# A joint query product, a VectorE ending and other fills in a four-layer attention and feed-forward kernel

**Trace summary.** How to read it: one execution, slowest core, us unless ns; L and a number is a source line. 1 busy time by engine, 2 the same in 40 slices (tenths; PEclk the granted TensorE clock), 3 DMA queues, 4 the chain that set the end, 5 groups by cost and what they waited for, 6 DMA issues and landing times. The chain is left out here.

```text
span 542.4 us, 10439 instructions; the slowest of 8 cores (537.1 to 542.4 us)
## 1 busy us (share of the span) xinstructions
PE 473.4 (87%) x4004; PEld 271.0 (50%) x4004; DVE 329.6 (61%) x734; ACT 309.5 (57%) x497; POOL 311.4 (57%) x239
## 2 busy tenths in 40 slices
PE   7789999869878999999998958896978999998585
PEld 5445554528323555555554546543654555545363
DVE  4698878159658465656564237424646888881473
ACT  5777898733513454545444415335657778997553
POOL 4899688317001877787778820030447997893034
PEclk8999999955569999999999968556979999999699
DMA  6200032050010000000000000001010000321000
GB/s 140 92 2 3 22 86 75 8 123 1 0 40 0 1 1 1 1 0 2 1 0 2 1 12 1 1 1 44 1 46 17 2 3 27 99 79 34 2 1 10
DMA packets 10108, 13.34 MB, mean 25 GB/s; under 512 B 3382, under 2 KB 5569, under 8 KB 9931
## 3 DMA queue, kind: packets, MB, share of 16 engines
q1 hardware_dynamic: 9899, 12.27, 8.5%
q10 hardware_dynamic: 160, 0.41, 0.3%
HBM read 12.54 MB, written 0.13 MB: 23 GB/s over the span
## 5 line engine op out<-in xcount | busy, mean ns | idle before, releaser
L750 DVE TENSOR_REDUCE a_mx<-a_ps_m 128x1 f32<-128x512 f32 x192 | 122.6, 685 | 27.9 <-PE a_ps_m L509 27.0
L637 ACT ACTIVATE a_prob<-a_ps_s 128x1024 f32<-128x1024 f32 (+1 forms) x112 | 105.2, 959 | 24.3 <-PE a_ps_s L466 20.6
L1428 DVE TENSOR_REDUCE a_mx<-a_ps_m 128x1 f32<-128x400 f32 (+1 forms) x128 | 68.9, 570 | 41.2 <-PE a_ps_m L1297 39.9
L1364 ACT ACTIVATE a_prob<-a_ps_s 128x1024 f32<-128x1024 f32 (+1 forms) x56 | 53.5, 960 | 51.7 <-PE a_ps_s L1274 51.5
L1502 POOL TENSOR_TENSOR a_sum_w<-a_sum_w,a_prob 128x1024 f32<-128x1024 f32 x32 | 75.3, 2352 | 8.7 <-ACT a_prob L1364 4.9
L509 PE MATMUL a_ps_m<-a_k,a_q 128*128 128x512 f16 (+1 forms) x256 | 70.2, 338 | 1.4 <-DVE a_mx L750 1.4
L466 PE MATMUL a_ps_s<-a_q,a_k 128*128 128x512 f16 (+1 forms) x208 | 63.2, 381 | 1.2 <-ACT a_q L669 0.7
L486 PE MATMUL a_ps_o<-a_prob,a_v 128*9 128x128 f32 (+1 forms) x1664 | 54.5, 273 | 0.0
L486 PEld LDWEIGHTS a_ps_o<-a_prob,a_v 128*9 128x9 f32 (+1 forms) x1664 | 40.7, 90 | 16.6 <-issue 16.2
L1286 PE MATMUL a_ps_o<-a_prob,ctx_v 128*64 128x256 f32 (+1 forms) x416 | 48.7, 383 | 0.0
L1498 POOL TENSOR_TENSOR a_sum_w<-a_prob 128x1024 f32<-128x1024 f32 x8 | 18.8, 2346 | 49.1 <-ACT a_prob L1364 49.1
(11 more groups left out here) (386 smaller groups left out, 823.8 us busy)
## 6 DMA issues: line engine op xcount, KB each, us to landing
a_raw_w<-in_f_wg SPq DMA_DIRECT2D x7, 256.0 KB, 5.0
a_raw_w<-in_f_wu SPq DMA_DIRECT2D x7, 256.0 KB, 3.1
a_raw_w<-in_f_wd SPq DMA_DIRECT2D x7, 256.0 KB, 3.1
weights<-in_f_we SPq DMA_DIRECT2D x1, 512.0 KB
weights<-in_a_wq SPq DMA_DIRECT2D x1, 512.0 KB, 4.9
weights<-in_a_wo SPq DMA_DIRECT2D x1, 512.0 KB, 8.0
weights<-in_f_w SPq DMA_DIRECT2D x2, 256.0 KB, 2.9
ctx_v<-in_ctxV SPq DMA_DIRECT2D x1, 416.0 KB, 5.7
```

The lines of the kernel that those rows point to most:

```text
L637: nc.scalar.activation(prob[0:n, m % PB, 0:width], op["slot"][0:n, 0:width], ACT.Exp).then_inc(ex, 1)
L750: nc.vector.reduce_max(mx[:, op["par"], op["j"], op["piece"]:op["piece"] + 1], bank[:, 0:n], AX.X).then_inc(mr, 1)
L1364: nc.scalar.activation(prob[0:n, m % PB, 0:width], ps_s[m % SB][0:n, 0:width], ACT.Exp).then_inc(ex, 1)
L1428: nc.vector.reduce_max(mx[:, op["q"], op["j"], op["piece"]:op["piece"] + 1], ps_m[(op["count"]["mm"] - 1) % MB][:, 0:n], AX.X).then_inc(mr, 1)
```

**Starting point.**

| what | value |
|---|---|
| time, median of 3 | 543.54 us |
| the profiled execution's own time | 544.23 us |
| its span, slowest core (core 1) | 542.4 us |
| spans of the 8 cores | 537.1 to 542.4 us |
| mean granted TensorE clock of the cores | 0.886 to 0.906 |
| busy in the span: TensorE, VectorE, ScalarE, GpSimd | 87%, 61%, 57%, 57% |
| sixteen-head attention on core 1 | 151 to 321 us |
| convolution part | 321.7 to 339.5 us |
| single-head attention | 341 to 370 us |
| one VectorE add of two 128x256 f32 tiles | 0.43 us |
| ScalarE's copy of a pair's queries, 128x512 | 0.60 us |

**Computes.**

```python
# layer 1 attention: 16 heads
qh = (q @ Wq).reshape(B, N, 16, 64); kh = (kv @ Wk)...; vh = (kv @ Wv)...
scores = einsum('bhnd,bhmd->bhnm', qh, kh) * 64 ** -0.5
out = einsum('bhnm,bhmd->bhnd', softmax(scores), vh) ... @ Wo + bo
# layer 1 feed-forward
h = bit_linear(layernorm(x), w1)            # 8-bit rows, ternary weights
h = silu(depthwise_conv1d(h, conv_w, conv_b))
x = x + bit_linear(h, w2)
# layer 2 attention: one head of 128
q, k, v = query @ Wq + bq, key @ Wk + bk, value @ Wv + bv
out = einsum('bqk,bke->bqe', softmax(einsum('bqe,bke->bqk', q, k)), v)
```

**Change tried.** In the sixteen-head attention the folded query weights are held once instead of twice, and one product makes the queries of both heads of a pair, one head in partitions 0 to 63 and the other in 64 to 127. ScalarE copies each half out and then copies it once more into the other half's partitions; VectorE makes the low part in two subtractions. For the last pair the sum of the exponentials beyond the third chunk goes to VectorE (TS), and the column sums (TN) and output products (TO) use banks of their own, the output product one head at a time. In the convolution part there are 8 fills in place of 7, and the Silu table is loaded ahead of the diagonal matrices. In the single-head attention the counts of fills change, and the product that spreads the output bias is moved from behind Q1 to a place behind the maximum products (XM).

```diff
@@ wide_attention
-        PAUSE = {"F": 2, "Q1": 1, "Q2": 3}
+        PAUSE = {"F": 3, "Q1": 1, "Q2": 2}
...
-        timed.append((-LEAD, dict(kind="X")))
+        timed += [(-LEAD - 0.2, dict(kind="XM")), (-LEAD, dict(kind="X"))]
...
+                if k == "XM":
+                    for q in range(QT):
+                        r = nc.tensor.matmul(ps_x[:, q * D:(q + 1) * D], g.ones[0:1, :], bo[:, :], start=True, stop=True)
+                    r.then_inc(bo_mm, 1)
                 if k in PAUSE or k == "M":
-                    fill_pause(nc, g, ps_s[0], PAUSE.get(k, 2 if op.get("first") else (op["count"]["mm"] + 1) % 2))
+                    fill_pause(nc, g, ps_s[0], PAUSE.get(k, 2 if op.get("first") else 1))
...
-                    if k == "Q1":
-                        for q in range(QT):
-                            r = nc.tensor.matmul(ps_x[:, q * D:(q + 1) * D], g.ones[0:1, :], bo[:, :], start=True, stop=True)
-                        r.then_inc(bo_mm, 1)
@@ folded_attention
-            timed += [(window - 3, q1), (window - 2.9, dict(kind="Q1D", **f)), (base - LEAD - 0.1, dict(kind="MF", **f)), (base - LEAD + 0.2, q2)]
+            timed += [(window - 3, q1), (window - 1.9, dict(kind="Q1D", **f)), (base - LEAD - 0.1, dict(kind="MF", **f)), (base - LEAD + 0.2, q2)]
...
-            timed += [(base + KT - 0.35, dict(kind="A", **f)), (base + KT + 3.2, dict(kind="N", **f)), (base + KT + 11.2, dict(kind="O", **f))]
+            timed.append((base + KT - 0.35, dict(kind="A", **f)))
+            if s < G - 1:
+                timed += [(base + KT + 3.2, dict(kind="N", **f)), (base + KT + 11.2, dict(kind="O", **f))]
+            else:
+                timed += [(base + after, dict(kind="TS", step=i, **f)) for i, after in enumerate((6.7, 6.8, 10.6, 10.65, 10.7))]
+                timed += [(base + KT + 1, dict(kind="TN", **f)), (base + KT + 2, dict(kind="TO", **f))]
...
+                elif k == "TN":
+                    pe.wait_ge(tail_sum, 5)
+                    pe.wait_ge(mr, at(op, "mr"))
+                    for q in range(QT):
+                        for j in range(HG):
+                            c0 = j * S + q * P
+                            r = nc.tensor.matmul(ps_m[0][:, q * HG + j:q * HG + j + 1], total[:, op["par"], c0:c0 + P], g.ones[:, 0:1], start=True, stop=True)
+                    r.then_inc(mj, 1)
+                elif k == "TO":
+                    pe.wait_ge(mf, at(op, "mf"))
+                    pe.wait_ge(ac, op["s"] + 1)
+                    for j in range(HG):
+                        part = slice(DC * j, DC * j + DC)
+                        for q in range(QT):
+                            r = nc.tensor.matmul((ps_w, ps_m[1])[j][:, q * D:(q + 1) * D], acc[part, op["par"], q * P:(q + 1) * P],
+                                                 wvo[part, op["s"], j, :], start=True, stop=True)
+                    r.then_inc(mj, 1)
...
-                        for j in range(HG):
-                            r = nc.tensor.matmul(ps_w[:, j * S:(j + 1) * S], wqk[:, op["s"] * HG + j, :, :].rearrange("p k c -> p (k c)"),
-                                                 g.xnT[:, 0, :], start=True, stop=True)
+                        heads = wqk[:, op["s"] * HG:(op["s"] + 1) * HG, :].rearrange("p j c -> p (j c)")
+                        r = nc.tensor.matmul(ps_w[:, 0:S], heads, g.xnT[:, 0, :], start=True, stop=True)
...
-                    nc.scalar.activation(q_a[:, op["par4"], :], ps_w[:, 0:N], ACT.Copy).then_inc(qc, 1)
+                    for j in range(HG):
+                        part, cols = slice(DC * j, DC * j + DC), slice(j * S, (j + 1) * S)
+                        nc.scalar.activation(q_a[part, op["par4"], cols], ps_w[part, 0:S], ACT.Copy).then_inc(qc, 1)
+                    for j in range(HG):
+                        part, cols = slice(DC * j, DC * j + DC), slice(j * S, (j + 1) * S)
+                        other = slice(DC * (1 - j), DC * (1 - j) + DC)
+                        act.wait_ge(qc, at(op, "qc", 2 * HG - 1 - j))
+                        nc.scalar.activation(q_a[other, op["par4"], cols], q_a[part, op["par4"], cols], ACT.Copy).then_inc(qc, 1)
...
-                    nc.vector.scalar_tensor_tensor(q_b[0:DC, op["par4"], :], q_a[0:DC, op["par4"], :], g.cols[0:DC, 5:6],
-                                                   ps_w[0:DC, 0:N], ALU.mult, ALU.add).then_inc(mf, 1)
+                    for j in range(HG):
+                        dve.wait_ge(qc, at(op, "qc", 2 * HG - 1 - j))
+                        nc.vector.tensor_tensor(q_b[0:DC, op["par4"], j * S:(j + 1) * S], ps_w[DC * j:DC * j + DC, 0:S],
+                                                q_a[DC * j:DC * j + DC, op["par4"], j * S:(j + 1) * S], ALU.subtract).then_inc(mf, 1)
...
+                elif k == "TS":
+                    i, m0 = op["step"], (G - 1) * NCH
+                    mine, other = sum_w[:, op["par"], :], sum_w[:, 1 - op["par"], :]
+                    chunk = lambda c: prob[:, (m0 + c) % PB, :]
...
+                        r = nc.vector.tensor_tensor(other, chunk(3), chunk(4), ALU.add)
...
+                        r = nc.vector.tensor_tensor(mine, mine, other, ALU.add)
...
+                        r = nc.vector.tensor_tensor(mine, mine, chunk(5), ALU.add)
...
+                        r = nc.vector.tensor_tensor(mine[0:LAST, 0:N], mine[0:LAST, 0:N], chunk(6)[0:LAST, 0:N], ALU.add)
+                    else:
+                        r = nc.vector.tensor_tensor(total[:, op["par"], :], mine[:, 0:N], mine[:, N:2 * N], ALU.add)
+                    r.then_inc(tail_sum, 1)
...
@@ gpsimd
-                if op["kind"] == "PV" and op["chunk"] > 0:
+                if op["kind"] == "PV" and 0 < op["chunk"] < (NCH if op["s"] < G - 1 else 3):
@@ conv_ffn
-            fill_pause(nc, g, ps_u, 7)
+            fill_pause(nc, g, ps_u, 8)
...
             nc.scalar.activation(g.std[:, :], g.mv[:, :, 1], ACT.Sqrt, bias=g.cols[:, 0:1]).then_inc(std_done, 1)
+            nc.scalar.activation(warm[:, :], g.ones[:, 0:1], ACT.Silu)
...
-            nc.scalar.activation(warm[:, :], g.ones[:, 0:1], ACT.Silu)
```

More of the change, by code:

```diff
@@ L910, in wide_attention @@
         timed += [(KT * total + 11, dict(kind="O", **f)), (KT * total + 12, dict(kind="OD", **f))]
-        timed.append((-LEAD, dict(kind="X")))
+        timed += [(-LEAD - 0.2, dict(kind="XM")), (-LEAD, dict(kind="X"))]
         assert total == 1 and G == 1 and H == 1 and biased
-        incs = {"X": {}, "S": dict(qk=1, ex=1), "PV": dict(pv=1), "M": dict(mm=1, mr=1), "MF": dict(nm=1),
+        incs = {"XM": {}, "X": {}, "S": dict(qk=1, ex=1), "PV": dict(pv=1), "M": dict(mm=1, mr=1), "MF": dict(nm=1),
                 "Q1": dict(mj=1, mf=1, qc=1), "Q1D": {}, "Q2": dict(mj=1, mf=1), "A": dict(ac=1),
@@ L1205, in folded_attention @@
         ac, xs, sp_ = sem("acc_out"), sem("x_added"), sem("summed")
+        tail_sum, tail_inverted, tail_added = sem("tail_sum"), sem("tail_inverted"), sem("tail_added")
         sized_up, means_done, tern = sem("sized_up"), sem("means_done"), [sem(f"ternary{k}") for k in range(2)]
@@ L1229, in folded_attention @@
         incs = {"WA": {}, "WM": dict(mj=1, mf=1), "WT": {}, "H": {}, "S": dict(qk=1, ex=1), "PV": dict(pv=1), "M": dict(mm=1, mr=1), "MF": dict(nm=1),
-                "Q1": dict(mj=1, mf=1, qc=1), "Q1D": {}, "Q2": dict(mj=1, mf=1), "A": dict(ac=1),
-                "N": dict(mj=1, mf=1), "O": dict(mj=1, mf=1, xs=QT * HG)}
+                "Q1": dict(mj=1, mf=HG, qc=2 * HG), "Q1D": {}, "Q2": dict(mj=1, mf=1), "A": dict(ac=1),
+                "N": dict(mj=1, mf=1), "O": dict(mj=1, mf=1, xs=QT * HG),
+                "TS": {}, "TN": dict(mj=1), "TO": dict(mj=1)}
         plan = Plan(timed, incs, dict(qk=0, ex=SB, pv=PB, mm=0, mr=MB, nm=0, mj=0, mf=1, qc=0, ac=0, xs=0))
@@ L1300, in emit @@
                         keep_busy()
+                elif k == "TN":
[15 more added lines that the diff above has]
+                    r.then_inc(mj, 1)
                 elif k in ("Q1", "Q2", "N", "O", "WM"):
-                    pe.wait_ge(mf, at(op, "mf", 1))
+                    pe.wait_ge(mf, at(op, "mf", incs[k]["mf"]))
                     if k == "Q1":
@@ L1434, in emit @@
                 elif k == "Q1D":
-                    dve.wait_ge(qc, at(op, "qc"))
-                    nc.vector.scalar_tensor_tensor(q_b[0:DC, op["par4"], :], q_a[0:DC, op["par4"], :], g.cols[0:DC, 5:6],
-                                                   ps_w[0:DC, 0:N], ALU.mult, ALU.add).then_inc(mf, 1)
+                    for j in range(HG):
+                        dve.wait_ge(qc, at(op, "qc", 2 * HG - 1 - j))
+                        nc.vector.tensor_tensor(q_b[0:DC, op["par4"], j * S:(j + 1) * S], ps_w[DC * j:DC * j + DC, 0:S],
+                                                q_a[DC * j:DC * j + DC, op["par4"], j * S:(j + 1) * S], ALU.subtract).then_inc(mf, 1)
                 elif k == "WM":
@@ L1485, in emit @@
                     dve.sem_inc(mf, 1)
```

(41 more changed lines are left out.)

**Estimate beforehand.** The prediction took TensorE to set the pace in the sixteen-head attention, with the ending as the larger term. Savings of 3.6 + 6.1 + 0.4 + 1 = 11 us gave 532.5 us, range 527 to 537.5.

**Effect.** The edit saved 1.3% of the run time.

The changed kernel takes 536.41 us, median of 4 runs (535.76 to 536.87), against 543.54 us before (median of 3 runs, 543.42 to 543.69). The ratio is 0.9869, 95% interval 0.9852 to 0.9886, so it is 1.3% faster: 7.1 us, where the forecast had 11. Executions in the chip's slower state (594.44 us for the kernel before, whose median is 543.62 us with it) are left out of every median here.

A forecast was written before the change was run, and what follows sets the result against it.

The forecast's parts named there:

- Ending: End of the sixteen-head attention: last adds on VectorE instead of GpSimd complete x at about 314.7 us, not 320.8; 6.1 us saved.
- Query product: Sixteen-head pair loop: one product for both heads takes half of 1.02 us, 0.5 us less for seven pairs, 3.6 us.
- ScalarE's additional copies: Sixteen-head attention: perhaps 0.8 us more per pair, charged nothing, as ScalarE idles half of the stage and its results are needed later.
- Convolution: Convolution part: the earlier Silu table load saves 0.4 us; the eighth fill fits in a wait.
- Single-head attention: The gamble, at clock 0.50 with TensorE full: added fills against the moved bias product and an earlier clock, net gain 1 us.
- the three fills: Single-head attention: three more fills of 0.79 us each between the maximum products cost 2 to 3 us.
- the bias product: Single-head attention: moving the bias product away wins 1.2 us.
- a clock that would rise earlier: Single-head attention: should the clock rise earlier, its score stage gets 3 us or more back.
- the two near-even chances: Whole kernel: faster by over 2% 0.5, within 2% 0.49; slower by over 2% had 0.01.

**Why the prediction was right in its range and wrong in one of its terms.**

The main cause of the measured outcome is the sixteen-head attention, 162.8 us before and 152.9 after: with the new ending alone it took 6.9 us less, with the joint query product alone 3.2 us less. The main reason that the gain is 7.1 us and not 11 is the fills between the maximum products of the single-head attention. With a fill ahead of only every second of these products, as before, the kernel took 533.62 us instead of 536.41 (ratios to the kernel before 0.9809 and 0.9869, which is 3.3 us), and the single-head attention 29.0 us instead of 32.4.

- **Ending, forecast 6.1 us, measured 6.9.** The step was: VectorE's adds end about when TensorE is through, and then come column sums, reciprocal, output products and additions. From the last exponential's end to the complete x it forecast 5.8 us; the trace has 5.4 us, where before it was 11.9 on the core that the forecast read and 12.2 on the others. A 1024-column add took 1.22 us, as estimated from the 256-column one. The step held; the context's copy, read as over at 311.3 us, only began then and ended at 311.7, which changed nothing, as the total came later.
- **Query product, forecast 3.6 us, measured 3.2 us.** The step halved 1.02 us to 0.5; it is 0.59, because the records overlap: each starts 0.21 us behind the one before and only the last counts with its whole 0.38 us. That ScalarE's additional copies would cost nothing held: over 110 us of the pair loop TensorE is busy 106.45 us, before and after.
- **Convolution, forecast 0.4 us, measured 0.6 us.** The table load moved as said. With the new ending alone, so with the old convolution code, ScalarE's copy that the first projection waits for started 4.88 us after the first statistics (core 1), behind the table load; in the changed kernel it started after 4.35 us (core 4), with the table loaded before. The products that it copies started alike, after 4.04 and 4.05 us. No run changed the table load or the eighth fill alone.
- **Single-head attention, forecast a gain of 1 us, measured a loss of 4.2 us at the median. This is the step that failed.** It named the three fills (2 to 3 us) and the bias product (1.2 us) and then balanced them with a clock that would rise earlier thanks to the fills. Two things were wrong in it. The maxima grew by 3.5 us, not 2 to 3, since a fill ahead of each product also keeps two products from running side by side: 1.17 us then carries one and not two. And the clock rose earlier on one core of eight only, where it was up at 336.04 us, before the first maximum product at 336.14, so the fills between these products had no part in it. With no fill between them the clock was at half for 17.0 to 23.9 us in this stage, in place of 27.3 us on seven cores, and the kernel took 531.91 us, so in this place more fills did not lift the clock sooner. The metric is the slowest core, so the one core with luck, 25.0 us, could not help.

That 536.41 us still lies inside the forecast range of 527 to 537.5, 1.1 us from its end, is due to the room given to this last term; of the two near-even chances, it was the one for a change within 2% (0.49) that came true. The single-head part of the change alone (counts of fills, place of the bias product), put into the kernel before, made it 547.25 us (ratio 1.0059), so it is a loss by itself and not by its meeting with the other parts. The other parts together, forecast at 3.6 + 6.1 + 0.4 = 10.1 us, gave 10.6 us: with the single-head part undone the changed kernel took 533.61 us, and the kernel before, timed beside it, 544.17. With the old fills between the products the measured 533.62 us is near the forecast 532.5.

Up to 1 us of the 4.2 is not this part's. With the whole single-head part undone that stage still took 29.2 us against 28.2 before; its clock stayed at half for 23.9 us on each core where four of eight cores had 20.5 us before. With the single-head part alone it took 32.2 us, so by that run only 0.2 us is left for the stages ahead.

What stays open is why the clock of the changed kernel rose on core 3 at 336.0 us and on core 0 at 355.0. The two ran the same instructions, busy 5.68 and 5.72 us in the 8 us ahead of the maxima. One difference stands in the trace: on core 3 the clock had fallen 0.8 us behind the convolution's last write, on the others between 0.2 us ahead of it and 0.3 us behind; with the single-head part alone core 3 was again the one with the early rise, and again the last to fall, 0.6 us behind that write. No run varied this, so it is not shown to be the cause.

The Trainium skill, page "TensorE: Matmul & The Clock Gate", Part 1, says that the clock gate was measured to let 4 or 8 of every 8 pulses pass and no number between, and that the same kernel can run a different number of products at the low level from one run to the next. The trace agrees, from core to core: granted clocks of 0.50 and 1.00 stand in the windows wherever a stretch has no change in it, and with the same work the clock of the changed kernel rose 6.8 us after its fall on one core and 27.3 us after it on seven. The same page, section "Single matmul latency", gives (219 + N) / 1.2 ns for a lone bf16 product over 128 rows at the low clock; by that, an estimate for 401 columns is 517 ns, and the trace has 0.51 us for a lone f16 product of this width over 64 rows.

**What to carry to other kernels.**

A fill that stands between two useful products is free only while TensorE has slack against the engine that consumes them; write down the period of one product and one fill at the low clock (1.17 us here) beside the consumer's (0.57 us) before adding one, and look whether the two products ran side by side without it. Sum by stage and by core, and test the parts of a bundled change apart: here 10 us of gain and 4 us of loss, by stage, were in one diff, and 3.4 us of the loss hung on one expression. An ending is a good place to move sums from a slow engine to one that has run out of work, as the last of its adds lie on the path: moving five of them, with banks of their own for the products behind, gave 6.9 us.

**What the runs showed that was not expected.**

In the changed kernel VectorE's first add of the ending took 2.51 us (301.05 to 303.56 on core 2) and the same shape 1.23 us directly after it. Beside the first, GpSimd's add ran from 300.12 to 302.48 us; during the second it was idle. So the first lost 1.28 us in the 1.43 us that the two ran together. All forty cores of the five kernels with this ending have the pair at 2.50 to 2.52 and 1.22 to 1.23 us. The slow one was hidden: VectorE still idled 0.84 us before the third add, whose exponentials came at 305.55. The Trainium skill, "GPSIMD Engine Reference", section "1. Specifications", states that the on-chip memory interfaces of GpSimd are shared with VectorE and that they contend where a VectorE instruction has two inputs there; the durations agree with it, though no run changed that overlap alone. Had the last three adds, 1.22, 0.69 and 0.69 us, met such a neighbour and doubled too, an estimate from these rows, 2.6 of the ending's 6.9 us would have been gone.

The single-head attention spread over 24.9 to 35.1 us between cores of one execution, with one and the same instruction stream (cores 3 and 4 of the kernel before with only the single-head part changed), and in the trace that went with the time at which the clock rose, 347.4 us on the one and not before the stage's end on the other.
